# Local attention by whole tiles in plain fp32, with a new order of the step on every engine

## The diff under test

Scores: q and k are no longer split into high and low parts. The transposed q and k of a tile are copied as fp32 (`qkT`), with the even head of a pair on rows 0 to 63 and the odd head on rows 64 to 127, and multiplied in plain fp32 with 64 rows each. Guess, maximum, scores and exponential take all 8 heads of a tile at once, into the two banks of `bank_set[0]`, instead of 4 heads in each of two halves. The halves of the weights and of the weighted sums are now the even and the odd heads.

Order: both weighted sums of a tile stand at the end of the step of its scores. The output transposes stand behind the next tile's q projection, the output projection is in one piece, the v projection is at the end of the step, one step earlier for its tile, and the transposes of y go to bank 0.

Engines: the floor under the sums of squares goes from GpSimd to VectorE (as a maximum over two columns), and so does the subtraction that makes the low part of the next feed-forward weights.

```diff
 # TensorE
-        def att_guess(t, t0, h):
+        def att_guess(c, t0):
+            pe.wait_ge(g.qk_bf_ready, c.times(1, t0 + 1))
+            wait(pe, g.exp_done, c.times(1, t0))
+            for i in range(C4):
                 for e in range(2):
+                    rows = slice(HD * e, HD * (e + 1))
+                    nc.tensor.matmul(bank[4 + e][:, i * P:(i + 1) * P], qk_bf[rows, i // 2, 0, i % 2, :],
+                                     qk_bf[rows, i // 2, 1, i % 2, :], start=i == 0, stop=False, skip_group_check=True)
+            for e in range(2):
+                last = nc.tensor.matmul(bank[4 + e], ident_bf[:, :], causal[:, :, :], start=False, stop=True,
+                                        skip_group_check=True)
...
-        def att_scores(t, t0, h):
-            for j in range(2):
-                last = scores_less_max(v[:, j, :, :], kh[:, j, :], kl[:, j, :], qh[:, j, :, :], ql[:, j, :, :],
-                                       nm[t.slot][h][:, 2 * j:2 * j + 2])
+        def att_scores(c, t0):
+            pe.wait_ge(g.qkT_kept, c.times(2, 2 * t0 + 2))
+            pe.wait_ge(g.max_ready, c.times(1, t0 + 1))
+            for i in range(C4):
+                for e in range(2):
+                    rows = slice(HD * e, HD * (e + 1))
+                    nc.tensor.matmul(bank[4 + e][:, i * P:(i + 1) * P], qkT[c.slot][rows, i // 2, 1, i % 2, :],
+                                     qkT[c.slot][rows, i // 2, 0, i % 2, :], start=i == 0, stop=False, skip_group_check=True)
+            for i in range(C4):
+                for e in range(2):
+                    less = nm[:, e * C4 + i:e * C4 + i + 1]
+                    last = nc.tensor.matmul(bank[4 + e][:, i * P:(i + 1) * P], broadcast(less, [P, P]), ident_bf[:, :],
+                                            start=False, stop=True, skip_group_check=True)
...
+        def att_weighted(d, t0, e):
...
+            pe.wait_ge(g.p2_ready, d.times(2, 2 * t0 + e + 1))
+            wait(pe, g.O_ready, d.times(2, 2 * t0 + e))
+            v = bank[6][:, 0:C4 * (HD + 1)].rearrange("p (c n) -> p c n", c=C4)
...
         def att_step(t0):
             def body(i):
                 a, b, c, d = i + 2, i + 1, i, i + (-1)
-                    att_scores(c, t0, 0)
-                    att_transpose_y(a, t0)
-                    att_weighted(d, t0, 1)
                     att_v(b, t0)
-                    att_guess(c, t0, 1)
+                    att_guess(c, t0)
                     att_qk(a, t0, 0)
                     att_transpose_o(d, t0)
+                    att_scores(c, t0)
+                    att_transpose_qk(b, t0, 0)
                     att_qk(a, t0, 1)
-                    att_transpose_qk(b, t0, 0)
-                    att_scores(c, t0, 1)
-                    att_weighted(c, t0, 0)
-                    att_output(d, t0, 0)
-                    att_guess(b, t0, 0)
-                    att_transpose_qk(b, t0, 1)
-                    att_output(d, t0, 1)
+                    att_transpose_qk(b, t0, 1)
+                    att_output(d, t0)
+                    att_transpose_y(a + 1, t0)
+                    att_v(a, t0)
+                    att_weighted(c, t0, 0)
+                    att_weighted(c, t0, 1)
 # ScalarE, its step after the change
+                    att_v(b, t0)
                     weights_high(c, t0)
                     att_squares(a, t0, 0)
                     att_oT(d, t0)
+                    att_exp(c, t0)
+                    att_keep_qkT(b, t0, 0)
                     att_squares(a, t0, 1)
+                    att_keep_qkT(b, t0, 1)
+                    att_p1(c, t0, 0)
+                    att_hT(a + 1, t0)
                     att_p1(c, t0, 1)
+                    att_qk_bf(b, t0)
+                    y_copy(a + 2, t0)
 # VectorE, its step after the change
+                    att_normalise(d, t0, 0)
+                    att_normalise(d, t0, 1)
+                    att_max(c, t0)
                     att_v(b, t0)
                     att_sums(a, t0, 0)
+                    att_floor(a, t0, 0)
                     att_oT(d, t0)
                     att_rotate(a, t0, l, 0)
-                    att_qk_lo(b, t0, 0)
+                    weights_low(c, t0)
                     att_sums(a, t0, 1)
+                    att_floor(a, t0, 1)
+                    att_p2(c, t0, 0)
+                    att_hT(a + 1, t0)
                     att_p2(c, t0, 1)
                     att_residual(d, t0)
                     att_rotate(a, t0, l, 1)
 # GpSimd, its step after the change
                     att_rnorm(a, t0, 0)
+                    att_mask(c, t0, 0)
                     att_mask(c, t0, 1)
                     att_qk_sum(a, t0, 0)
                     att_qk_scale(a, t0, 0)
                     att_rnorm(a, t0, 1)
+                    att_qk_sum(a, t0, 1)
+                    att_qk_scale(a, t0, 1)
```

More of the change, by code:

```diff
@@ L256, in program @@
     neg_half = sb("neg_half", [P, H * 2])
+    sums = sb("sums", [P, 2, H, 2])
     causal = sb("causal", [P, 4, P], bf16)
@@ L286, in program @@
     z_sb = sx("z_sb", [P, 2, D])
-    sx("beside_masked", [P, 4608])
     zT = sx("zT", [P, C2, 2, P])
@@ L303, in program @@
     qk = [sa(f"qk{i}", [P, 2, INNER]) for i in range(2)]
[L305 to L313, removed]
+    qkT = [sa(f"qkT{i}", [P, 2, 2, 2, P]) for i in range(2)]
+    qk_bf = sa("qk_bf", [P, 2, 2, 2, P], bf16)
+    nm = sa("nm", [P, H], bf16)
+    E = sa("E", [P, 2, C4, P])
+    p1 = [sa(f"p1{e}", [P, C4, P], fp16) for e in range(2)]
+    p2 = [sa(f"p2{e}", [P, C4, P], fp16) for e in range(2)]
+    rinv = sa("rinv", [P, 2, C4])
     O = sa("O", [P, INNER])
     OT_hi, OT_lo = (sa(n, [P, C4, P], f32r) for n in ("OT_hi", "OT_lo"))
-    sa("set_off", [P, 592])
+    sa("set_off", [P, 2688])
     v_hi = [sa(f"v_hi{i}", [P, H, HD + 1], fp16) for i in range(2)]
@@ L385, in yT_bank @@
     def yT_bank(a):
-        return bank[{0: 5, 1: 4}.get(a.c, 7) if a.j is None else 7]
+        return bank[{0: 5, 1: 4}.get(a.c, 0) if a.j is None else 0]
     def qk_bank(a, t0, n):
@@ L451, in split_product @@
             return nc.tensor.matmul(out_ap, l_lo, r_hi, start=False, stop=last)
[L453 to L461, removed]
         def project_z(h):
@@ L625, in att_transpose_y @@
             pe.wait_ge(g.y_tile_ready, a.times(1, t0 + 1))
[L626 to L631, removed]
+            if a.j is not None or a.c >= 2:
+                pe.wait_ge(g.qk_ab_ready, a.times(2, 2 * t0 - 1))
             for c in range(C2):
@@ L646, in att_qk, with att_v, att_transpose_qk @@
                     pe.wait_ge(g.att_w_made, PAIRS if t0 == 0 else PAIRS + GROUPS)
-            if (a.c, n) == (1, 0) and a.j is None:
-                pe.wait_ge(g.x_ready, PAIRS)
[L649 to L657, removed]
+            if n == 1:
+                wait(pe, g.qk_ab_ready, a.times(2, 2 * t0))
+            project(a, n, qk_bank(a, t0, n)).then_inc((g.q_ready, g.k_ready)[n], 1)
+        def att_v(a, t0):
+            if a.j is None and a.c == 0:
+                pe.wait_ge(g.x_ready, PAIRS)
+            wait(pe, g.v_lo_ready, a.times(1, t0))
+            project(a, 2, bank[2]).then_inc(g.v_ready, 1)
+        def att_transpose_qk(b, t0, h):
             if h == 0:
-                pe.wait_ge(g.qk_ready, t.times(2, 2 * t0 + 2))
-            if h == 1:
-                pe.wait_ge(g.qk_lo_ready, t.times(2, 2 * t0 + h))
+                pe.wait_ge(g.qk_ready, b.times(2, 2 * t0 + 2))
+            wait(pe, g.qkT_kept, b.times(2, 2 * t0 + h))
             v = bank[3][:, :].rearrange("p (n j t) -> p n j t", n=2, j=2)
@@ L665, in att_transpose_qk @@
                     cols = slice((2 * h + j) * P, (2 * h + j + 1) * P)
-                    last = nc.tensor.transpose(v[:, n, j, :], qk[t.slot][:, n, cols], ident)
+                    last = nc.tensor.transpose(v[:, n, j, :], qk[b.slot][:, n, cols], ident)
             last.then_inc(g.qkT_ready, 1)
-        def att_guess(t, t0, h):
-            pe.wait_ge(g.qk_bf_ready, t.times(2, 2 * t0 + h + 1))
-            v = bank[4][:, :].rearrange("p (j e t) -> p j e t", j=2, e=2)
-            for j in range(2):
+        def att_guess(c, t0):
+            pe.wait_ge(g.qk_bf_ready, c.times(1, t0 + 1))
+            wait(pe, g.exp_done, c.times(1, t0))
+            for i in range(C4):
@@ L694, in att_weighted @@
[L694 to L705, removed]
-            last.then_inc(g.PV_ready, 1)
@@ new lines, in att_weighted @@
+        def att_weighted(d, t0, e):
+            if e == 0:
+                pe.wait_ge(g.v_lo_ready, d.times(1, t0 + 1))
+                if d.j is None and d.c == 0:
+                    wait(pe, g.y_ffn_ready, t0 // B * 2 * GROUPS + FIRST)
+            pe.wait_ge(g.p2_ready, d.times(2, 2 * t0 + e + 1))
+            wait(pe, g.O_ready, d.times(2, 2 * t0 + e))
+            v = bank[6][:, 0:C4 * (HD + 1)].rearrange("p (c n) -> p c n", c=C4)
+            for i in range(C4):
```

(195 more changed lines are left out.)

84 lines of the change are left out of this document (21 added, 63 removed).

## What the kernel has to compute

```python
h = shift_token(x)
q, k, v = split(h @ wqkv)            # 8 heads of 64
q = l2norm(q) * qs; k = l2norm(k) * ksc
q, k = rotary_xpos(q, k)
sim = einsum('bhid,bhjd->bhij', q * 8.0, k)
attn = softmax(where(j > i, -max, sim))
x = x + (attn @ v) @ wo
h = layernorm(shift_token(x)) * lg + lb
a, g = split(h @ w1 + b1)
x = x + (a * gelu(g)) @ w2 + b2
```

## Where the time went without the edit

| what | before |
|---|---|
| time, median of 3 runs (lowest to highest) | 819.79 us (818.99 to 822.7) |
| the profiled execution: time / span | 818.33 us / 816.6 us |
| TensorE matmul busy | 746.1 us (91%) |
| VectorE busy | 602.5 us (74%) |
| ScalarE busy | 446.7 us (55%) |
| GpSimd busy | 462.8 us (57%) |
| granted TensorE clock, mean | 0.983 |

### One profiled run, no edit

One profiled execution on the slowest core, in us unless ns is written; L12 is line 12 of the kernel. 1 busy time (PEld: TensorE's weight loads), 2 busy tenths in 40 slices (PEclk: granted clock), 3 DMA queues, 4 the chain that ended last, 5 costly groups with the idle time before them and its releaser, 6 DMA issues. The chain is left out here.

```text
span 816.6 us, 18538 instructions
## 1 busy us (share of the span) xinstructions
PE 746.1 (91%) x6480; PEld 617.2 (76%) x6480; DVE 602.5 (74%) x1281; ACT 446.7 (55%) x896; POOL 462.8 (57%) x532
## 2 busy tenths in 40 slices
PE   3899999877999999997899998999999998799998
PEld 2688887666877878776788886777777877688887
DVE  3356767557999999998744646899999999566543
ACT  2333444315777776775434434777777777444332
POOL 3423433247998998992033515898998996022030
PEclk9899999987999999999999999999999999999999
DMA  8100000200000000000300020000000000000000
GB/s 300 65 16 16 14 13 0 80 32 1 5 6 4 6 5 5 7 6 7 109 1 0 0 110 1 1 8 4 6 6 3 6 7 5 9 15 13 26 26 26
DMA packets 12592, 19.85 MB, mean 24 GB/s; under 512 B 928, under 2 KB 11648, under 8 KB 11904
## 3 DMA queue, kind: packets, MB, share of 16 engines
q1 hardware_dynamic: 12544, 19.21, 6.8%
HBM read 15.03 MB, written 2.10 MB: 21 GB/s over the span
## 5 line engine op out<-in xcount | busy, mean ns | idle before, releaser
L1517 POOL TENSOR_TENSOR rnorm<-ss,neg_half 128x8 f32<-128x8 f32 x64 | 107.1, 1673 | 6.2 <-POOL ss L1514 1.8
L449 PE MATMUL bank<-att_hi,hT_hi 128*128 128x512 f32 x188 | 84.9, 451 | 5.0 <-DVE hT_lo L1072 4.9
L922 ACT ACTIVATE squares<-bank 128x512 f32<-128x512 f32 x62 | 37.1, 598 | 75.3 <-PE bank L451 75.3
L1524 POOL TENSOR_TENSOR qk<-qk_a,qk_b 128x512 f32<-128x512 f32 x60 | 77.0, 1284 | 0.0
L451 PE MATMUL bank<-att_hi,hT_lo 128*128 128x512 f32 x188 | 76.2, 405 | 0.0
L450 PE MATMUL bank<-att_lo,hT_hi 128*128 128x512 f32 x188 | 76.0, 404 | 0.0
L856 ACT ACTIVATE x_E<-bank_set 128x1024 f32<-128x1024 f32 x32 | 31.0, 1022 | 80.2 <-PE bank_set L536 80.2
L1125 DVE TENSOR_REDUCE x_nm<-bank_set 128x8 bf16<-128x1024 f32 x32 | 37.7, 1219 | 43.2 <-PE bank_set L520 43.2
L1530 POOL TENSOR_TENSOR qk<-qk,rnorm 128x512 f32<-128x512 f32 x64 | 66.9, 1045 | 2.9
L1072 DVE TENSOR_TENSOR qm_lo<-bank,qm_hi 64x256 fp32r<-64x256 f32 x128 | 53.6, 419 | 13.8 <-ACT k_hi L851 12.9
L449 PE MATMUL bank_set<-ffn_hi,u_hi 128*128 128x256 f32 x192 | 60.6, 316 | 0.7 <-DVE u_lo L1072 0.7
(11 more groups left out here) (168 smaller groups left out, 2610.8 us busy)
## 6 DMA issues: line engine op xcount, KB each, us to landing
stage<-in_wffn SPq DMA_DIRECT2D x2, 2176.0 KB, 8.8
stage<-in_watt SPq DMA_DIRECT2D x2, 2048.0 KB, 10.6
ctx_sb<-in_ctx SPq DMA_DIRECT2D x8, 256.0 KB, 2.9
out<-y_all SPq DMA_DIRECT2D x8, 256.0 KB, 2.1
y_shift<-y_all SPq DMA_DIRECT2D x32, 63.5 KB
x_all<-in_x SPq DMA_DIRECT2D x1, 1792.0 KB, 11.3
wx_sb<-in_wx SPq DMA_DIRECT2D x1, 1024.0 KB, 7.3
select_sb<-in_select SPq DMA_DIRECT2D x1, 384.0 KB, 6.2
```

Source lines behind the costliest of these rows:

```text
L449: nc.tensor.matmul(out_ap, l_hi, r_hi, start=first, stop=False)
L1517: nc.gpsimd.tensor_tensor(rnorm[:, n, :], ss[:, n, :], neg_half[:, 0:H], ALU.pow).then_inc(g.rnorm_ready, 1)
L1524: nc.gpsimd.tensor_tensor(qk[a.slot][:, n, :], qk_a[:, n, :], qk_b[:, n, :], ALU.add).then_inc(g.qk_sum, 1)
```

## Measured

New time over old: 1.0771, so slower.

The changed kernel takes 884.25 us (median of 4 runs, 879.71 to 887.95) against 820.38 us before (median of 4 runs timed beside it): a ratio of 1.0771, 95% interval 1.0739 to 1.0802. It is slower by 64 us. The profiled execution took 879.71 us, with a span of 878.0 us.

What follows compares the result with a forecast made beforehand. TensorE, VectorE and GpSimd were all nearly full in attention; their relief would mostly be lost to a wait between the weighted sums. A step 0.4 us shorter, 32 times, saves 13 us: 807 us, range 778 to 832.

Steps and rivals of the forecast that it cites:

- the engines' own work falls: Attention stage: VectorE loses about 2.5 us a step, gains about 0.6; GpSimd and TensorE relieved; by work alone step below 11 us.
- plain fp32 scores on row halves to overlap: TensorE's attention scores: eight products on halves match cross attention's 1.08 us; with maxima about 1.7 us, against 2.34 a tile.
- The rival that this would fail: Attention scores: products on row halves do not overlap; part of the 833 us case; slower by over 0.5% given 0.30.
- the new order gives most of it back: Attention stage: second weighted sum waits on one bank for VectorE's normalisation of the first; step about 12.1 us, not below 11.
- the walk through the new order: Attention step walked through with old durations: about 12.1 us, 0.4 us less, 32 times, 13 us.
- The strongest way to the other side: Attention step: halves do not overlap, wait between sums grows to 3 us; step 12.9, time 833 us; slower given 0.30.
- the 0.4 us of the forecast: Attention step: predicted saving per step, from 12.5 to about 12.1 us, over 32 steps.

## Looking back

### Why the prediction was wrong

The forecast was 807 us, 778 to 832; measured were 884.25 us, where the kernel before took 820.38 us.

**The main cause of the slowdown is a wait that the new order made.** The two weighted sums of a tile were put next to each other on one bank, so the second waits until VectorE has normalised the first, and VectorE does that only after the residual and the rotation of k. TensorE stands still there 32 times, 81.2 us in all. With that normalisation moved ahead of the residual and the rotation, and nothing else, the kernel takes 808.48 us; with the second sum in a bank of its own, 801.74 us. Both are below the kernel before, timed beside them at 819.46 us, so the rest of the change is a gain once that wait is shortened.

- *That the engines' own work falls* was right. VectorE's busy time fell by 29 us and GpSimd's by 42 us, and TensorE's by 37 us in the run with a bank of its own for the second sum, where the clock is as high as before. The forecast took plain fp32 scores on row halves to overlap; they do: eight took 1.09 us from start to start against the 1.08 us taken from cross attention, and 1.55 us with the maxima against 1.7 us forecast. The rival that this would fail did not come.
- *That the new order gives most of it back, through a wait between the two sums,* was right in mechanism and place, down to what stands in front of the normalisation. Its price was wrong. The step that failed is the walk through the new order with the durations of the old kernel, which gave a step 0.4 us shorter than before. Measured from the first to the last slice of the weight subtraction, which runs once a step, the step was 2.11 us longer (14.18 against 12.07 us). Three terms were missing or too small: the clock, operations that became longer, and the wait with what leads up to it.
- *The clock.* The walk has no term for it. The rows show TensorE at two levels, 2.4 GHz (a granted clock of 1.00) and 1.2 GHz (0.50), and the lower one behind some of the waits: after a wait of 2.27 us that ended at 260.36 us the clock of the changed kernel is 0.50 from 262 to 264 us, and after one of 2.84 us that ended at 290.02 us it stays at 1.00. The distance between the starts of the 128 x 512 products shows the same, 0.43 us behind the first wait (262.41, 262.84, 263.27) and 0.23 us behind the second (291.50, 291.73). The rows are the timeline after (the first is the second sum's first product, with its wait in brackets) and, below it, stretches of 1 us (us; busy us and, in brackets, count of PE, PEld, DVE, ACT, POOL; clock; DMA share; GB/s):

```profile
260.36 0.19 PE L690 MATMUL bank_set<-v_hi,p 128*128 128x65 f16 x1 [2.27 <-DVE O L1251]
...
262.41 0.63 PE L446 MATMUL bank<-att_lo,hT_hi 128*128 128x512 f32 x1
262.84 0.63 PE L447 MATMUL bank<-att_hi,hT_lo 128*128 128x512 f32 x1
263.27 0.63 PE L445 MATMUL bank<-att_hi,hT_hi 128*128 128x512 f32 x1
...
291.50 0.39 PE L446 MATMUL bank<-att_lo,hT_hi 128*128 128x512 f32 x1
...
291.73 0.40 PE L447 MATMUL bank<-att_hi,hT_lo 128*128 128x512 f32 x1
```

```profile
262.00:263.00 1.00, 1.00 (x4) 0.81 (x3) 0.77 (x1) 0.00 (x0) 0.13 (x1) 0.50 0.07 22
263.00:264.00 1.00, 1.00 (x4) 0.81 (x3) 1.00 (x2) 0.00 (x0) 0.00 (x0) 0.50 0.00 1
...
291.00:292.00 1.00, 1.00 (x6) 0.79 (x5) 0.78 (x2) 0.57 (x2) 0.80 (x1) 1.00 0.07 22
```

  Three steps of the changed kernel in which the clock fell, from the slice at 237.69 us to the one at 283.02 us, took 15.1 us each; the next five, to 350.41 us, at a clock of 1.00, 13.5 us each. With ten products that nobody reads put into the wait, the clock was full in these stretches and the kernel took 847.61 us: 36.6 us less, paid for with added work. The Trainium skill tells in "TensorE: Matmul & The Clock Gate", section "HAM oscillation — how this bites in real kernels", of a kernel whose waits, returning in each turn of its loop, let the clock fall again in every turn. The trace agrees that such waits can cost more than themselves, but here the clock fell behind some of them and not behind others; what decides is not shown.
- *Durations taken over from the old neighbours.* The subtraction that makes the low part of the weights took 768 ns before; in the new order it took 1044 ns, since GpSimd's sum and scaling of q, 128 x 512 each, now run beside it. Two of them stand on the chain to the normalisation. On the timeline of the changed kernel one starts at 285.07 us, while GpSimd's sum runs from 284.51 to 285.79, and ends at 286.35; the other starts at 286.61, while the scaling runs from 285.88 to 287.25, and ends at 287.81. Both end 0.56 us behind GpSimd. With GpSimd's next norm (128 x 8) put ahead of those operations, the subtraction took 694 ns and the kernel 857.81 us, 26.4 us less. In that run:

```profile
280.88 1.88 POOL L1493 TENSOR_TENSOR rnorm<-ss,neg_half 128x8 f32<-128x8 f32 x1 [0.81 <-DVE ss L1229]
281.86 0.69 DVE L1051 TENSOR_TENSOR p<-E,p 128x512 f16<-128x512 f32 x1
...
282.73 1.27 POOL L1500 TENSOR_TENSOR qk<-qk_a,qk_b 128x512 f32<-128x512 f32 x1
282.81 0.68 DVE L1210 TENSOR_TENSOR qk_a<-bank,rot_scaled 128x512 f32<-128x512 f32 x1
...
284.08 1.04 POOL L1506 TENSOR_TENSOR qk<-qk,rnorm 128x512 f32<-128x512 f32 x1
```

  The Trainium skill says in "SBUF — State Buffer", section "SBUF: two separate sides", that VectorE with two SBUF inputs and a reading GpSimd lock each other out of a port pair for a whole instruction. The trace agrees in part. The subtraction, which reads two SBUF tiles, grew beside the sum and the scaling; GpSimd's scaling, which then starts during a subtraction, grew too, to 1.37 us from the 1.04 us of this run; and the rotation (`qk_a`), which reads one operand from PSUM, keeps its 0.68 us beside the sum. But a subtraction that lies wholly inside the norm, which also reads SBUF, took 0.69 us, so no lock for that whole instruction shows, as far as the profile's rough spans on GpSimd tell. A longer subtraction also costs only where something waits for it: with the second sum in a bank of its own it took 1094 ns, in a kernel faster than before.
- *The wait itself.* With the wait filled and the subtractions short at once, the kernel takes 833.55 us, a step of (385.8 - 196.7) / 15 = 12.61 us, by this count 0.54 us longer than before and not 0.4 us shorter. So about 0.9 us a step was missing from the walk even at full clock. On its timeline the second sum still starts 2.28 us behind the last start of the first (3.03 us in the rows of the changed kernel, 286.99 to 290.02), only that eight products that nobody reads fill the time:

```profile
278.37 0.19 PE L692 MATMUL bank_set<-v_hi,p 128*128 128x65 f16 x1
...
278.39 2.09 PE L741 MATMUL bank<-att_hi 128*128 128x512 f32 x8
...
280.65 0.19 PE L690 MATMUL bank_set<-v_hi,p 128*128 128x65 f16 x1 [0.16 <-DVE O L1254]
```

  The chain of work that the profile follows in that run goes through ScalarE's and VectorE's parts of the weights, the residual, the rotation and the division to this second sum. The forecast gives no figure for the wait that it walked with, so how much of the 0.9 us is the wait and how much lies in handoffs between the engines stays open.
- *The strongest way to the other side* was told as products that do not overlap and a wait of 3 us, together 833 us. The products did overlap, and the wait came out at 2.5 us on average, up to 3.5 us; the time is 51 us above that. Filling the wait and shortening the subtractions took 36.6 and 26.4 us off alone and 50.7 us together, so the two costs, of which the forecast had neither, are not quite separate; that 50.7 and 51 us agree is in part luck, since half of that rival did not come.

What sets the step once the wait is gone is not shown. With the second sum in a bank of its own VectorE is busy 117.42 us of the 130 us from 210 to 340 us, TensorE 116.88 us and GpSimd 110.47 us, at a granted clock of 1.00. The step is 11.68 us there, 0.39 us less than before. That it is the 0.4 us of the forecast is luck, for the forecast counted on a wait that this kernel does not have. No run puts GpSimd's new order and the second bank together.

### What to carry to other kernels

When two products share a bank and something must empty it between them, look at where that something stands in the other engine's order: a short pair of operations (here 0.17 and 0.42 us) behind three others costs all of them. Putting it first, or giving the second product a bank, was worth 76 and 82 us of 884. When a walk through a new order finds a wait on TensorE that returns in every step, price it twice, once as a wait and once as products that may run at the lower clock behind it, and do not take over the duration of an operation whose neighbours on other engines have changed.

### What the runs showed of the hardware

- Adding work made the kernel faster: ten products of 128 x 512 in a wait of 2.5 us, in 30 of the 32 tiles, took 36.6 us off, with the mean granted clock going from 0.928 to 0.984.
- The clock did not fall behind each of these waits: 0.83 in one stretch of 20 us and 1.00 in the next, with waits of 2.27 and 2.83 us in the first and of 2.84 us in the second.
- The two-input subtraction of 128 x 512 on VectorE took 1044 ns on average (up to 1528 ns) where GpSimd's wide operations run beside most of them, and 694 ns (674 to 720 ns) where GpSimd's norm of 128 x 8 does.
